# Cosine attention on one core: coarse and fine parts of a reciprocal on rows of their own, and half of an inversion one unit later

## The chip, the cores and the metric

The program runs on one core of a Trainium2 chip. The metric is the device time of one execution in microseconds (us). Engines are called as the profile calls them: PE is TensorE (PEld its weight loads), DVE is VectorE, ACT is ScalarE, POOL is GpSimd, SP is the engine that issues most transfers.

## The reference, cut to what matters

The program computes two transformer layers over 16 sequences of 256 tokens with 128 channels: softmax attention, a mixture of experts, a linear "cosformer" attention with 16 heads of 64, and a quantised feed-forward layer, each with a residual and a layer norm. The change lies in the cosformer attention:

```python
Qp, Kp = relu(x @ Wq + bq), relu(x @ Wk + bk)          # per head, 64 wide
V = x @ Wv + bv
# causal: step t sums over s <= t
num[t] = sum_s cos(pi/(2T) * (t - s)) * (Qp[t] . Kp[s]) * V[s]
den[t] = sum_s cos(pi/(2T) * (t - s)) * (Qp[t] . Kp[s])
out = num / max(den, 1e-6)
return out @ Wo + bo
```

(The reference writes this as a scan with a cosine and a sine state; since cos(a)cos(b) + sin(a)sin(b) = cos(a - b), the sums above are the same.)

## The kernel before, in words

The kernel is written engine by engine: each engine has its own list of instructions, in the order in which they are called in the source, and engines meet at semaphores. The cosformer stage takes one sequence ("batch", `b`, 16 of them) per step and overlaps three of them: step `b` projects sequence `b + 1`, scores sequence `b`, and finishes sequence `b - 1`. A step has 12 units `j`. The loop over steps is written out for the first and last ones and loops over four steps at a time between them (`over_sequences`).

On PE, function `cosformer` walks pairs of units. `project3(nxt, j)` (lines L1021 and L1028) makes the projections of the next sequence. `scores3(b, i)`, called at even units, makes two units' products of keys and queries in two PSUM banks (L1043); before it starts pair `i` it waits until DVE has taken both units of the pair before, since the banks are the same ones. `weigh3` (L1066, L1071) multiplies the weights with V into bank 4 and, with the constant `ones3`, sums the denominators into bank 5: head `r` of a group `g` sums into row `32 * r + g`, and the other rows of each block of 32 get zeros. `spread3(prev, v)` (L1086) takes the inverse denominators, which lie on 16 of 128 rows, to the rows of all the heads' channels by a product with the 0/1 matrix `spread_r`. Its operands are float32r, so the inverse is kept as a coarse part and a fine remainder (`recs[:, 0]` and `recs[:, 1]`) and both are multiplied with the same matrix, the second added to the first in PSUM. The pairs of `spread3` stand behind units 7 and 9 of the projections. `out_project3` (L1095) closes a step.

On DVE, function `cosformer` goes through the same 12 units. `weight3(b, j)` (L1533) multiplies unit `j` of the scores with the cosine table; it is what PE's `scores3` waits for. `invert3(prev, half)` clips the denominators (L1555, first half only), and then for 128 of 256 tokens inverts (L1557), rounds to the coarse part (L1560) and subtracts for the fine part (L1562). Both halves must be done before `spread3` starts. `divide3` (L1544) multiplies the numerators with what `spread3` left in PSUM. Between them stand `add_experts` (unit 5: L1468, L1473, L1477), `sum_moments` (unit 6) and `apply_sum` (unit 9) of the sequence two ahead, `add_bias3` (L1519, units 8 to 11), and `residual3` (L1571 to L1582) at the end. The last step has pieces of the next stage between its units (`beside`), and the last sequence's own inversion comes behind the loop.

The part of DVE's unit loop that the change touches:

```python
for j in range(UNITS):
    if b.valid():
        weight3(b, j)
...
    if j in (3, 4) and prev.valid():
        invert3(prev, j - 3)
    if 6 <= j < 10 and prev.valid():
        divide3(prev, j - 6)
```

Of the kernel before, what the change touches and what calls it, by code (L numbers as in the profile page):

```python
# [18 lines left out]
F32 = mybir.dt.float32  # L19
# [5 lines left out]
ALU = mybir.AluOpType  # L25
# [3 lines left out]
P = 128  # L29
D = 128  # L30
B, S = 16, 256
N = B * S
NT = N // P
# [7 lines left out]
NE, HID = 8, 512  # L41
EXP = NE + 1
HC = HID // P
H1, DH1 = 16, 64
# [7 lines left out]
HG = 4  # L52
# [53 lines left out]
def wait(eng, sem, value):  # L106

    if not isinstance(value, int) or value > 0:
        eng.wait_ge(sem, value)
# [56 lines left out]
def build(nc, t):  # L166
    ctx = ExitStack()
    with ctx:
        def sb(name, shape, dt=F32):
            return ctx.enter_context(nc.sbuf_tensor(name, shape, dt))  # L170

        def sem(name):
            return ctx.enter_context(nc.semaphore(name))


        bank = [ctx.enter_context(nc.psum_tensor(f"bank{i}", [P, 512], F32)) for i in range(8)]
# [21 lines left out]
        identb = sb("identb", [P, P], BF16)  # L198
        maskb = sb("maskb", [P, P], BF16)
        dtab = sb("dtab", [P, S])  # L200
        rank = sb("rank", [P, NE])
        wr = sb("wr", [P, NE])
        bparts = sb("bparts", [P, NS, BCOL], BF16)
        brem = sb("brem", [P, 2, BCOL])
# [27 lines left out]
        den3, rec3 = pieceB3(S), pieceB3(S)  # L232
# [3 lines left out]
        spread = pieceB3(8 * P).rearrange("p (c n) -> p c n", c=8)  # L236
# [14 lines left out]
        den_step = sem("den_step")  # L251
        spread_ready = sem("spread_ready")
        ones3 = sb("ones3", [P, HG, 32])
# [72 lines left out]
        spread_r = sb("spread_r", [P, 8, P], F32R)  # L326
        xt3 = sb("xt3", [P, 2, 2, S], F32R)
        recs = sb("recs", [P, 2, S], F32R)
# [298 lines left out]
        def _(pe):  # L627
# [448 lines left out]
            def spread3(b, v):  # L1076

                if v == 0:
                    pe.wait_ge(den_step, b.count(7, 7))

                    wait(pe, ln3_step, b.count(6, -5))

                wait(pe, att3_done, b.count(HG, v - 1))
                for i in range(2):
                    for part in range(2):
                        last = nc.tensor.matmul(bank[6 + v % 2][:, i * S:(i + 1) * S],  # L1086
                                                spread_r[:, 2 * v + i, :], recs[:, part, :],
                                                start=(part == 0), stop=(part == 1))
                last.then_inc(spread_ready, 1)

            def out_project3(b):
# [76 lines left out]
            transpose4(1)  # L1168
            up4(1)
            spread3(last_b, 0)  # L1170
            pe.wait_ge(hT_copied, 2)
            spread3(last_b, 1)
# [17 lines left out]
        def _(dve):  # L1190
# [3 lines left out]
            nc.vector.memset(ones3[:, :, :], 0.0).then_inc(ones_step, 1)  # L1194
            dve.wait_ge(ones_step, 1)
            for g in range(HG):
                nc.vector.memset(ones3[:, g, g:g + 1], 1.0)
            nc.vector.memset(epsc[:, :], EPS)
            nc.vector.memset(mhalf[:, :], -0.5).then_inc(consts, 1)

# [119 lines left out]
                return ap.rearrange("p (n o) -> p n o", o=1).to_broadcast([P, NT, NE])  # L1320

            logits = bank[2][:, 0:NT * NE].rearrange("p (n e) -> p n e", e=NE)
            ranks = rank[:, None, :].to_broadcast([P, NT, NE])

            dve.wait_ge(sc_ready, UNITS * B)
            dve.wait_ge(max_ready, UNITS * B)
# [195 lines left out]
            def weight3(b, j):  # L1522

                dve.wait_ge(s3_ready, b.count(UNITS, j + 1))
                half, odd, u, pairs = unit3(j)
                if j % 6 == 0:

                    wait(dve, num_ready, b.count(8, 4 * half - 4))
                if u == 2:
                    shape, tab = [P, 4, P], dtab[:, 0:P]  # L1530
                else:
                    shape, tab = [P, 2, S], dtab[:, :]
                nc.vector.tensor_tensor(ET3[:, j, :].rearrange("p (h q) -> p h q", h=shape[1]),  # L1533
                                        bank[2 + j % 2][:, :].rearrange("p (h q) -> p h q", h=shape[1]),
                                        tab[:, None, :].to_broadcast(shape), op=ALU.mult).then_inc(s3_taken, 1)
# [12 lines left out]
            def invert3(b, half):  # L1548

                q = slice(half * P, (half + 1) * P)  # L1550
                if half == 0:
                    dve.wait_ge(num_ready, b.count(8, 8))

                    wait(dve, spread_ready, b.count(HG, 0))
                    nc.vector.tensor_scalar(den3, bank[5][:, 0:S], 1e-6, None, ALU.max).then_inc(den_step, 1)  # L1555
                    dve.wait_ge(den_step, b.count(7, 1))
                nc.vector.reciprocal(rec3[:, q], den3[:, q]).then_inc(den_step, 1)  # L1557

                dve.wait_ge(den_step, b.count(7, 3 * half + 2))
                nc.vector.tensor_copy(recs[:, 0, q], rec3[:, q]).then_inc(den_step, 1)  # L1560
                dve.wait_ge(den_step, b.count(7, 3 * half + 3))
                nc.vector.tensor_tensor(recs[:, 1, q], rec3[:, q], recs[:, 0, q].bitcast(F32),  # L1562
                                        op=ALU.subtract).then_inc(den_step, 1)

            def residual3(b):
                dve.wait_ge(o3_ready, b.count(1, 1))
# [17 lines left out]
            def apply3(b):  # L1584
                dve.wait_ge(rstd3_step, b.count(2, 2))
                at = b.count(TPB)
                for i in range(TPB):
                    x = X[:, at + i, :] if b.fixed() else X[:, bass.ds(at + i, 1), :].rearrange("p o d -> p (o d)")
                    last = nc.vector.tensor_scalar(x, yres[:, i, :], mv[:, i, 0:1], rstd[:, i:i + 1],
                                                   ALU.subtract, ALU.mult)  # L1590
                last.then_inc(xn3_done, 1)

            def cosformer(b, beside={}):
                nxt, prev, prev2 = b.plus(1), b.plus(-1), b.plus(-2)
                for j in range(UNITS):
                    if j in beside:
                        beside[j]()
                    if b.valid():
                        weight3(b, j)
                    if j == 0 and prev2.valid():  # L1600
                        apply3(prev2)
                    if j in (3, 4) and prev.valid():
                        invert3(prev, j - 3)
                    if 6 <= j < 10 and prev.valid():
                        divide3(prev, j - 6)
                    if b.plus(2).valid():
                        if j == 5:
                            add_experts(b.plus(2))
                        if j == 6:
                            sum_moments(b.plus(2))  # L1610
                        if j == 9:
                            apply_sum(b.plus(2))
                    if j >= 8 and nxt.valid():
                        add_bias3(nxt, j - 8)
                if prev.valid():
                    residual3(prev)
# [3 lines left out]
            for n in range(FRONT, NBLK):  # L1620
                shared_sum(n)
            before_values()
            over_sequences(dve, -1, cosformer, end=B - 1)


# [553 lines left out]
def heads_dealt():  # L2179

    return np.arange(D).reshape(2, 2, HG, DK0).transpose(3, 1, 0, 2).reshape(D)


def constants():

    bf16 = mybir.dt.np(BF16)
    half = DK0 // 2
    inv = np.float32(10000.0) ** (np.float32(-2.0) * np.arange(half, dtype=np.float32) / np.float32(DK0))
    ang = np.arange(S, dtype=np.float32)[None, :] * inv[:, None]
    d = np.arange(P) % DK0  # L2190
    sign = np.where(d % 2 == 0, -1.0, 1.0)[:, None]
    rope = np.stack([np.cos(ang)[d // 2], sign * np.sin(ang)[d // 2]], 1).astype(np.float32)[heads_dealt()]
    at = np.arange(P)
    mask = np.where(at[None, :] <= at[:, None], 0.0, BIG).astype(bf16)
    ones = np.ones((NS, 4, 8 * S))
    sumb = np.stack([np.triu(np.ones((P, P)), 1), np.ones((P, P))], 1).astype(bf16)
    rows = np.concatenate([np.arange(TCOLS), P * np.arange(NT)]).astype(np.float32)
    number = (P * np.arange(NT)[None, :] + at[:, None] - ID0).astype(np.float16)
    table = np.broadcast_to(np.arange(P)[None, :, None], (P, P, PER)).astype(np.float16)
    keepm = np.ones((P, NE, NT + 1), np.float32)  # L2200
    keepm[:, :, 0] = 0.0
    moec = np.concatenate([np.broadcast_to(rows, (P, len(rows))), keepm.reshape(P, -1)], 1)
    apart = np.arange(S)[None, :] - at[:, None]
    dtab = np.where(apart >= 0, np.cos(np.pi / (2.0 * S) * apart), 0.0).astype(np.float32)
    spread = np.zeros((P, 8, P), np.float32)
    for h in range(H1):
        spread[32 * (h % 4) + h // 4, h // 2, DH1 * (h % 2):DH1 * (h % 2 + 1)] = 1.0
    rank = np.broadcast_to(np.arange(NE, 0, -1, dtype=np.float32), (P, NE))
    return {"rope": rope, "identf": np.eye(P, dtype=np.float32), "identb": np.eye(P).astype(bf16), "maskb": mask,
            "ones": ones.astype(bf16), "sumb": sumb, "table": table, "number": number, "moec": np.ascontiguousarray(moec), "dtab": dtab, "rank": np.ascontiguousarray(rank), "spread": spread}  # L2210

# [36 lines left out]
```

## Time and profile before

| | us |
|---|---|
| median of 3 runs (lowest, highest) | 1213.28 (1212.28, 1214.44) |
| the profiled execution's own time | 1209.49 |
| its span, first to last instruction | 1207.7 |
| PE busy | 1078.6 (89%) |
| DVE busy | 716.9 (59%) |
| POOL busy | 450.1 (37%) |
| ACT busy | 432.4 (36%) |
| mean granted clock of PE, as a share of 2.4 GHz | 0.951 |

The cosformer steps take the stretch from about 607 us to 1126 us of the span. How to read the rows further down: the windows give busy time of each engine in a stretch; the chain of waits goes back from the last instruction to what released each one, so its pieces add up to the time; the timeline lists instructions of an engine in order, with the idle time before them and who ended it in brackets. A duration of a PE row holds the modelled tail of its last product, so that two neighbours overlap a little; differences between starts do not have that.

### The profile page before, as it was taken

The page shows a single profiled execution, that of the slowest core. Times are in us where ns is not written, and L with a number is a line of the kernel's source. Part 1 is how long each engine was busy: PE and PEld are TensorE (multiplying, and loading weights), DVE is VectorE, ACT ScalarE, POOL GpSimd, SP SyncE. Part 2 cuts the span into 40 slices and gives each one's busy share as a digit, 9 for nine tenths or more (in the row PEclk, how much of TensorE's full clock was granted, in tenths as well). Part 3 has the DMA queues.
Part 4 walks back from the last instruction along what each step waited for, and adds up shares of the span by engine and source line. Part 5 has one row for each costly group of instructions (what it writes and reads, how often), then busy time and mean ns, then how long its engine had stood idle before and what let it go on. Part 6 is the DMA issues. An engine that isn't in the chain of part 4 may idle for free.

```text
span 1207.7 us, 27360 instructions
## 1 busy us (share of the span) xinstructions
PE 1078.6 (89%) x9673; PEld 809.6 (67%) x9696; DVE 716.9 (59%) x1738; ACT 432.4 (36%) x919; POOL 450.1 (37%) x881
## 2 busy tenths in 40 slices
PE   2678888888899999999889999989999999997996
PEld 1345555545678888888767777777776777775775
DVE  2668888883293444444345656656656666556652
ACT  1156666665441222332532222222222222220364
POOL 3157667765362344431431222222222122201264
PEclk7689999997598999999999999999999999998999
DMA  4755444423211111112200000000000000000001
GB/s 109 161 133 126 93 91 90 85 48 92 72 34 49 49 52 53 54 52 40 92 12 8 10 10 10 10 12 10 10 10 8 5 10 11 10 1 1 1 27 44
DMA packets 56708, 54.21 MB, mean 45 GB/s; under 512 B 8255, under 2 KB 47551, under 8 KB 56583
## 3 DMA queue, kind: packets, MB, share of 16 engines
q1 hardware_dynamic: 46074, 38.95, 13.8%
q0 software_dynamic: 4320, 8.86, 3.0%
q10 hardware_dynamic: 6192, 4.74, 1.4%
q8 instruction: 81, 1.33, 0.5%
q14 instruction: 41, 0.34, 0.1%
HBM read 36.96 MB, written 15.56 MB: 43 GB/s over the span
## 4 chain that ended last, share of the span: by engine, by line
PE 73%; DVE 14%; issue 4%; DMA 4%; ACT 2%; POOL 1%; ACTq 0%; SPq 0%; DVEq 0%; POOLq 0%
PE bank L1043 8%; PE bank L1066 8%; PE bank L1021 6%; PE bank L957 6%; PE bank L1095 5%; PE bank L934 5%; PE bank L1028 5%; DVE nm L1227 4%; PE bank L1071 4%; PE bank L723 3%; PE bank L944 3%; PE bank L1086 3%; PE bank L1142 2%; PE bank L1152 2%; DVE arenaB L1557 2%
## 5 line engine op out<-in xcount | busy, mean ns | idle before, releaser
L1533 DVE TENSOR_TENSOR ET<-bank,dtab 128x512 f32<-128x512 f32 x192 | 129.5, 683 | 110.5 <-PE bank L1043 110.1
L1227 DVE TENSOR_REDUCE nm<-bank 128x2 f32<-128x512 f32 (+1 forms) x192 | 123.2, 683 | 47.1 <-PE bank L684 46.3
L1722 ACT ACTIVATE ET<-bank 128x512 f32<-128x512 f32 x192 | 110.2, 597 | 93.9 <-PE bank L703 90.4
L1043 PE MATMUL bank<-arenaA 64*128 64x128 f32 (+1 forms) x1024 | 111.1, 346 | 24.4 <-DVE ET L1533 24.4
L1021 PE MATMUL bank<-xt,wqkv 128*128 128x256 f32 x768 | 120.3, 297 | 11.6 <-POOL xt L2121 5.2
L1021 PEld LDWEIGHTS bank<-xt,wqkv 128*128 128x128 f32 x768 | 98.8, 191 | 35.5 <-issue 22.5
L1858 ACT ACTIVATE arenaB<-bank 128x512 f32<-128x512 f32 x62 | 37.2, 599 | 237.4 <-PE bank L1071 230.0
L2058 POOL DMA_INDIRECT spare<-x,idx x71 | 67.4, 949 | 116.4 <-PE bank L922 95.3
L1043 PEld LDWEIGHTS bank<-arenaA 64*128 64x128 f32 x1024 | 75.9, 187 | 48.2 <-issue 19.0
L1869 ACT ACTIVATE arenaA<-bank,bq 128x256 f32<-128x256 f32 x128 | 60.9, 476 | 113.9 <-PE bank L1021 113.9
L1066 PE MATMUL bank<-ET,arenaC 128*64 128x256 f32 (+1 forms) x1024 | 98.6, 335 | 0.0
L1958 POOL TENSOR_SCALAR_AFFINE_SELECT ET<-ET 128x256 f32<-128x256 f32 (+1 forms) x192 | 92.7, 483 | 0.0
L1066 PEld LDWEIGHTS bank<-ET,arenaC 128*64 128x64 f32 x1024 | 64.1, 138 | 29.1 <-issue 2.7
L679 PE MATMUL bank<-arenaA 48*128 48x256 bf16 (+1 forms) x512 | 40.1, 258 | 45.8 <-DVE nm L1227 30.2
L957 PE MATMUL bank<-w,arenaB 128*128 x568 | 78.8, 282 | 0.0
L1443 DVE CAST xsT<-bank 128x128 fp32r<-128x128 f32 x71 | 20.7, 292 | 95.0 <-PE bank L922 95.0
L1953 POOL TENSOR_TENSOR beat<-mhalf 128x1 f32<-128x1 f32 x192 | 41.0, 213 | 89.0 <-ACT ET L1722 88.8
L957 PEld LDWEIGHTS bank<-w,arenaB 128*128 128x128 f32 x568 | 69.0, 192 | 0.9
L2089 POOL DMA_INDIRECT lead<-y,idxs x64 | 62.1, 970 | 17.3 <-issue 17.3
L1828 ACT ACTIVATE spare<-bank 128x128 f32<-128x128 f32 x71 | 19.7, 278 | 127.9 <-PE bank L957 127.9
L2095 POOL TENSOR_TENSOR veps<-mv,epsc 128x2 f32<-128x2 f32 x16 | 3.0, 189 | 161.7 <-DVE mv L1487 161.7
L1028 PE MATMUL bank<-wqkv,xt 128*128 128x512 f32 x192 | 61.2, 428 | 0.5 <-ACT arenaA L1869 0.2
(223 smaller groups left out, 2219.0 us busy)
## 6 DMA issues: line engine op xcount, KB each, us to landing
scr<-arenaC SPq DMA_DIRECT2D x16, 384.0 KB, 3.0
arenaA<-scr SPq DMA_DIRECT2D x32, 192.0 KB
y<-spare SPq DMA_DIRECT2D x71, 64.0 KB
arenaA<-scr SPq DMA_DIRECT2D x32, 128.0 KB
w<-in_w ACTq DMA_DIRECT2D x16, 256.0 KB, 4.9
arenaC<-in_xT SPq DMA_DIRECT2D x16, 128.0 KB, 2.8
arenaA<-scr SPq DMA_DIRECT2D x32, 64.0 KB
x<-X SPq DMA_DIRECT2D x4, 512.0 KB, 5.4
```

What stands on the lines that cost most here:

```text
L957: last = nc.tensor.matmul(out, hidT[:, k % 2, c * P:(c + 1) * P], w2[:, bass.ds(e, 1), c, :].rearrange("p o d -> p (o d)"), start=False, s ...
L1021: last = nc.tensor.matmul(ps[:, k * S:(k + 1) * S], wqkv[v][:, k, j * P:(j + 1) * P], x[:, u, :], start=(n == 0), stop=(n == 2))
L1028: last = nc.tensor.matmul(ps[:, :], x[:, u, i * P:(i + 1) * P], wqkv[v][:, 2, half * 512:(half + 1) * 512], start=(n == 0), stop=(n == 2))
L1043: last = nc.tensor.matmul(bank[2 + odd][:, n * n_q:(n + 1) * n_q], QK[rows, b.rem % 2, 1, pair, k0:k0 + P], QK[rows, b.rem % 2, 0, pair, k ...
L1066: last = nc.tensor.matmul(bank[4][rows, (r // 2) * S + k * P:(r // 2 + 1) * S], Vc[:, b.rem % 2, k, h, :], w, start=(k == 0 and r < 2), st ...
L1227: nc.vector.tensor_reduce(out, bank[2 + i % 2][:, :].rearrange("p (h k) -> p h k", k=keys), axis=AX.X, op=ALU.max, negate=True).then_inc(m ...
L1533: nc.vector.tensor_tensor(ET3[:, j, :].rearrange("p (h q) -> p h q", h=shape[1]), bank[2 + j % 2][:, :].rearrange("p (h q) -> p h q", h=sh ...
L1722: nc.scalar.activation(ET[:, 3 * g + u, :], bank[i % 2][:, :], ACT.Exp, scale=DK0 ** -0.5).then_inc(exp_done, 1)
L1869: nc.scalar.activation(QK[:, nxt.rem % 2, k, j, :], bank[j % 2][:, k * S:(k + 1) * S], ACT.Relu, bias=bias[:, j:j + 1]).then_inc(relu_done, 1)
L1958: nc.gpsimd.affine_select(out=e, in_=e, compare_op=ALU.is_ge, fill=zero, base=0, pattern=[[0, n], [1, P]], channel_multiplier=-1).then_inc ...
L2058: nc.gpsimd.indirect_dma_start(xs[:, k % 4, :], None, x1[:, :], bass.IndirectOffsetOnAxis(ap=idx[:, k:k + 1], axis=0)).then_inc(xs_in[k % ...
L2089: nc.gpsimd.indirect_dma_start(yg[:, slot, k * TPB + i, :], None, y1[:, :], bass.IndirectOffsetOnAxis(ap=idxs[:, slot, k, i:i + 1], axis=0 ...
```

## The change

It has two parts. In the first, `ones3` gets a second column of ones per group, so that each denominator is summed into two rows of bank 5, `32 * r + g` and `32 * r + 4 + g`; the clip, the inversion and the rounding run on all 128 rows as before. The third operation of the inversion becomes a `scalar_tensor_tensor`: coarse part times a per-row factor plus the inverse. The factor (a ninth column of the constant `rank`) is 0 except on the second rows, where it is -1. So `recs[:, 1]` holds the coarse part on the first rows and the fine part on the second. The matrix `spread` has ones on both rows, and `spread3` multiplies once per 256 columns in place of twice. In the second part, the second half of the inversion is called at unit 5 in place of unit 4, behind `weight3(b, 5)`.

```diff
-        rank = sb("rank", [P, NE])
+        rank = sb("rank", [P, NE + 1])
...
                 for i in range(2):
-                    for part in range(2):
-                        last = nc.tensor.matmul(bank[6 + v % 2][:, i * S:(i + 1) * S],
-                                                spread_r[:, 2 * v + i, :], recs[:, part, :],
-                                                start=(part == 0), stop=(part == 1))
+                    last = nc.tensor.matmul(bank[6 + v % 2][:, i * S:(i + 1) * S], spread_r[:, 2 * v + i, :],
+                                            recs[:, 1, :], start=True, stop=True)
...
             for g in range(HG):
-                nc.vector.memset(ones3[:, g, g:g + 1], 1.0)
+                for row in (g, HG + g):
+                    nc.vector.memset(ones3[:, g, row:row + 1], 1.0)
...
-                nc.vector.tensor_tensor(recs[:, 1, q], rec3[:, q], recs[:, 0, q].bitcast(F32),
-                                        op=ALU.subtract).then_inc(den_step, 1)
+                nc.vector.scalar_tensor_tensor(recs[:, 1, q], recs[:, 0, q].bitcast(F32), rank[:, NE:NE + 1], rec3[:, q],
+                                               op0=ALU.mult, op1=ALU.add).then_inc(den_step, 1)
...
-                    if j in (3, 4) and prev.valid():
-                        invert3(prev, j - 3)
+                    if j in (3, 5) and prev.valid():
+                        invert3(prev, j // 2 - 1)
...
     for h in range(H1):
-        spread[32 * (h % 4) + h // 4, h // 2, DH1 * (h % 2):DH1 * (h % 2 + 1)] = 1.0
-    rank = np.broadcast_to(np.arange(NE, 0, -1, dtype=np.float32), (P, NE))
+        for row in (h // 4, HG + h // 4):
+            spread[32 * (h % 4) + row, h // 2, DH1 * (h % 2):DH1 * (h % 2 + 1)] = 1.0
+    fine = np.where(at % 32 // HG == 1, -1.0, 0.0)
+    rank = np.concatenate([np.broadcast_to(np.arange(NE, 0, -1), (P, NE)), fine[:, None]], 1).astype(np.float32)
```

DVE's order, in a step of the loop, from the end of the first half of the inversion to the start of `add_experts`, before (L1562 ends a half, L1533 is `weight3` of units 4 and 5, L1557 to L1562 between them is the second half, L1468 opens `add_experts`; the register rows compute wait values):

```order
L1562 TENSOR_TENSOR recs<-arenaB,recs 128x128
L1524 REGISTER_ALU
L1533 TENSOR_TENSOR ET<-bank,dtab 128x512
L1557 RECIPROCAL arenaB<-arenaB 128x128
L1559 REGISTER_ALU
L1560 CAST recs<-arenaB 128x128
L1561 REGISTER_ALU
L1562 TENSOR_TENSOR recs<-arenaB,recs 128x128
L1524 REGISTER_ALU
L1533 TENSOR_TENSOR ET<-bank,dtab 128x512
L109 REGISTER_ALU
L1468 ISA
```

The same place with the change (its lines are one less: L1561 is the third operation, L1532 `weight3`):

```order
L1561 SCALAR_TENSOR_TENSOR recs<-recs,rank,arenaB 128x128
L1523 REGISTER_ALU
L1532 TENSOR_TENSOR ET<-bank,dtab 128x512
L1523 REGISTER_ALU
L1532 TENSOR_TENSOR ET<-bank,dtab 128x512
L1556 RECIPROCAL arenaB<-arenaB 128x128
L1558 REGISTER_ALU
L1559 CAST recs<-arenaB 128x128
L1560 REGISTER_ALU
L1561 SCALAR_TENSOR_TENSOR recs<-recs,rank,arenaB 128x128
L109 REGISTER_ALU
L1467 ISA
```

The two `weight3` now stand next to each other, and the second half of the inversion stands between them and `add_experts`.

PE's order in the same step, from `project3` of unit 6 to `weigh3` of the step's own sequence, before (L1043 is `scores3` of units 6 and 7, L1086 both calls of `spread3`):

```order
L1021 MATMUL bank<-xt,wqkv 128x256 x6
L109 REGISTER_ALU
L1043 MATMUL bank<-arenaA 128x256 x4
L109 REGISTER_ALU
L1021 MATMUL bank<-xt,wqkv 128x256 x6
L1079 REGISTER_ALU
L109 REGISTER_ALU
L1086 MATMUL bank<-recs,spread_r 128x256 x8
L109 ISA
L1066 MATMUL bank<-ET,arenaC 64x256 x4
```

and with the change:

```order
L1021 MATMUL bank<-xt,wqkv 128x256 x6
L109 REGISTER_ALU
L1043 MATMUL bank<-arenaA 128x256 x4
L109 REGISTER_ALU
L1021 MATMUL bank<-xt,wqkv 128x256 x6
L1079 REGISTER_ALU
L109 REGISTER_ALU
L1085 MATMUL bank<-recs,spread_r 128x256 x4
L109 ISA
L1066 MATMUL bank<-ET,arenaC 64x256 x4
```

The order is the same; 8 products of `spread3` became 4, here and at the second such place of each step.

## Rows read from the trace of the kernel before

**Rows 1.** The page: busy us of each engine (share of the span) xinstructions.
```profile
PE 1078.6 (89%) x9673; PEld 809.6 (67%) x9696; DVE 716.9 (59%) x1738; ACT 432.4 (36%) x919; POOL 450.1 (37%) x881
```

**Rows 2.** Windows: stretch, its length, busy us (instructions) by engine, granted clock, DMA share, GB/s.
```profile
850.00:875.00 25.00, 25.00 (x239) 19.21 (x240) 13.73 (x30) 6.54 (x15) 6.85 (x13) 1.00 0.05 12
...
1100.00:1125.00 25.00, 20.21 (x194) 14.76 (x191) 15.45 (x38) 1.79 (x3) 1.48 (x3) 0.86 0.00 1
```

**Rows 3.** Chain of waits, one step of the loop (start us, us, what).
```profile
840.82 1.11 PE bank L1043 x16
...
842.57 0.95 DVE arenaB L1557
...
844.01 0.69 DVE ET L1533
...
844.75 1.13 PE bank L1043 x8
...
846.79 0.95 PE bank L1086 x8
...
852.83 0.94 PE bank L1086 x8
```

**Rows 4.** Timeline of PE, the same step (start us, us, instruction, [idle before <- releaser]).
```profile
841.84 1.69 PE L1021 MATMUL bank<-xt,wqkv 128*128 128x256 f32 x12
844.75 1.13 PE L1043 MATMUL bank<-arenaA 64*128 64x256 f32 x8 [1.22 <-DVE ET L1533]
...
850.80 1.13 PE L1043 MATMUL bank<-arenaA 64*128 64x256 f32 x8
```

**Rows 5.** Timeline of PE, first step, where no sequence is being inverted yet.
```profile
614.38 1.70 PE L1021 MATMUL bank<-xt,wqkv 128*128 128x256 f32 x12
616.00 1.13 PE L1043 MATMUL bank<-arenaA 64*128 64x256 f32 x8
```

**Rows 6.** Timeline of DVE, the same first step.
```profile
614.49 1.29 DVE L1533 TENSOR_TENSOR ET<-bank,dtab 128x512 f32<-128x512 f32 x2 [1.43 <-PE bank L1043]
```

**Rows 7.** Timeline of DVE, the step of rows 3 and 4.
```profile
841.96 0.69 DVE L1533 TENSOR_TENSOR ET<-bank,dtab 128x512 f32<-128x512 f32 x1
...
844.61 0.16 DVE L1468 COPY gs<-gsel 128x4 f32 x1
...
845.97 0.68 DVE L1533 TENSOR_TENSOR ET<-bank,dtab 128x512 f32<-128x512 f32 x1
847.36 0.69 DVE L1544 TENSOR_TENSOR arenaB<-arenaB,bank 128x512 f32<-128x512 f32 x1 [0.70 <-PE bank L1086]
847.96 0.48 DVE L1483 BATCH_NORM_STATS2 bst<-yres 128x6 f32<-128x128 f32 x2
...
848.70 0.66 DVE L1533 TENSOR_TENSOR ET<-bank,dtab 128x512 f32<-128x512 f32 x1
```

**Rows 8.** Timeline of PE: first and last of 14 such waits, one per step.
```profile
645.77 1.13 PE L1043 MATMUL bank<-arenaA 64*128 64x256 f32 x8 [1.31 <-DVE ET L1533]
...
1076.37 1.13 PE L1043 MATMUL bank<-arenaA 64*128 64x256 f32 x8 [1.31 <-DVE ET L1533]
```

**Rows 9.** Lines L1562, L1473, L1557, L1197: count, ns min/median/max, first and last start.
```profile
L1562 DVE TENSOR_TENSOR recs<-arenaB,recs x32: 291/293/295, 642.6 to 1137.7; 128x128 fp32r<-128x128 f32 x32
...
L1473 DVE SCALAR_TENSOR_TENSOR yres<-lead,gs,X x32: 344/348/353, 585.0 to 1043.9; 128x128 f32<-128x128 f32 x32
...
L1557 DVE RECIPROCAL arenaB<-arenaB x32: 941/949/954, 641.4 to 1136.4; 128x128 f32<-128x128 f32 x32
...
L1197 DVE MEMSET ones<- x4: 59/59/59, 4.6 to 4.6; 128x1 f32 x4
```

**Rows 10.** Timeline of PE, the last step (the sequence behind it is not projected).
```profile
1110.52 2.08 PE L1043 MATMUL bank<-arenaA 64*128 64x256 f32 x8 [4.79 <-DVE ET L1533]
1112.53 1.84 PE L1086 MATMUL bank<-recs,spread_r 128*128 128x256 f32 x8
```

**Rows 11.** Chain of waits behind the loop: first of the last sequence's two groups.
```profile
1139.61 0.94 PE bank L1086 x8
```

More of the change, by code:

```diff
@@ L1322, in _ @@
             logits = bank[2][:, 0:NT * NE].rearrange("p (n e) -> p n e", e=NE)
-            ranks = rank[:, None, :].to_broadcast([P, NT, NE])
+            ranks = rank[:, None, 0:NE].to_broadcast([P, NT, NE])
             dve.wait_ge(sc_ready, UNITS * B)
```

## The prediction

> **What bounds the kernel now.** I read the page first: PE is busy for 89% of the span and DVE for 59% [rows 1], so the question is whether PE's own work and PE's own waits change. Next the windows: in the cosformer steps PE is busy without a gap in whole windows, at full clock (granted 1.00, that is 2.4 GHz), while DVE is busy for 13.73 of 25 us [rows 2]. Then the chain of waits over one step. It runs along PE from piece to piece, and leaves PE once per step: behind `scores3` of units 4 and 5 it goes over to DVE, to the second half of the inversion and to `weight3` of unit 5, and comes back to PE at 844.75 [rows 3]. PE's timeline shows the same as 1.22 us of idle time ahead of `scores3` of units 6 and 7, ended by L1533 [rows 4]. There are 14 such waits, one in each step from the second to the fifteenth, from 1.22 to 1.31 us [rows 8]. So a step's length is PE's work plus this one wait, and the change touches both.
>
> **Part one: the wait.** What PE loses is more exact by starts than by the idle entry. In the step shown the pair of projections starts at 841.84 and `scores3` at 844.75, 2.91 us later [rows 4]. In the first step, where no inversion stands in DVE's queue, the same pair takes 1.62 us from start to start [rows 5]. The loss is 2.91 - 1.62 = 1.29 us. There DVE does the two `weight3` back to back, 614.49 to 615.78 [rows 6], and PE goes on at 616.00 with no idle entry [rows 5]: that is the order which the change makes for every step.
>
> With the change, `weight3` of unit 5 can start at 842.57, where the inversion's second half began [rows 3]. With 0.69 us of its own it ends at 843.26, and PE hears of it about 0.05 us later (844.70 to 844.75 before), at 843.31. PE asks for it at 841.84 + 1.62 = 843.46. That leaves 0.15 us, so I let the whole wait go: 14 x 1.29 = **18.1 us**.
>
> **What is late next.** The second half now stands ahead of `add_experts`, of `weight3` of units 6 and 7 and of `divide3`. It starts 0.60 us behind `weight3` (844.01 to 844.61 [rows 3, 7]), at 843.17, and is 844.01 - 842.57 = 1.44 us long [rows 3]; so `add_experts` starts at 844.61, the same as before. All of DVE up to `weight3` of unit 7 then keeps its old times or gains: unit 6 at 845.97, `divide3` 0.60 later, at 846.6 (before it idled 0.70 for `spread3`, until 847.36), `sum_moments` at 847.2, unit 7 another 0.74 later at 847.9, done at 848.6 [rows 7]. PE asks for unit 7 at 843.46 + (850.80 - 844.75) - 0.47 = 849.04 [rows 4], with 0.47 from part two. That leaves about 0.4 us. `spread3` wants the inverse at 843.46 + (846.79 - 844.75) = 845.5 [rows 3], and has it at 844.7. Behind unit 7 DVE waits for PE again, so nothing carries over to the next step. Both margins are thin, 0.15 and 0.4 us, and they are what the sum hangs on.
>
> **Part two: half of the products.** Per step the chain has two groups of eight, 0.95 and 0.94 us [rows 3], so 0.118 us for one product. Four go from each group: 0.945 us per step, 14 x 0.945 = **13.2 us**. No other engine covers these; the chain passes through them.
>
> The Trainium skill, "TensorE: Matmul & The Clock Gate", section "Back-to-back issue gap", gives N / 2.4 + 2.5 ns between isolated products, an estimate of 109 ns for 256 columns. By it 128 products are 14.0 us, by the rows 128 x 0.118 = 15.1; the sum would be 1.1 us smaller. I take the rows, which hold what the stream with its weight loads really takes.
>
> **The last step and the last sequence.** In the last step PE's wait is 4.79 us [rows 10] since pieces of the next stage stand in DVE's queue too; the half inversion in it is still 1.44 us, which goes. Its first group of eight takes 1.84 us [rows 10], in a window whose granted clock is 0.86 on average [rows 2], so a part of it ran at the lower level (1.2 GHz). Half of it is 0.9; for the second group I take half of 0.95. From 1.44 + 0.9 + 0.5 = 2.8 I take off 0.4, since what moves up into the slow stretch may run slow too: **2.4 us**. The last sequence's inversion stands behind the loop in one piece and does not move; its two groups of eight (0.94 [rows 11]) lose **0.9 us**.
>
> **What is added.** A `scalar_tensor_tensor` in place of a subtraction, 32 times. At the same shape the trace has 348 ns for it on other operands against 293 [rows 9]: 0.055 us more for each half, inside the margins of 0.15 and 0.4. I cost it at nothing, covered by PE's projections; without that cover it is 28 x 0.055 = 1.5 us. Its far end is the dearest DVE row of this shape, the inversion's 949 ns [rows 9]; I stay with 348, which is the same operation. Four more one-column memsets of 59 ns at the start [rows 9]: at most 0.24 us, taken as nothing in the sum and kept in the range. The ninth column of a small constant, and the sums for a second row, which go along in products of the same shape, cost nothing.
>
> **Sum:** 18.1 + 13.2 + 2.4 + 0.9 = 34.6, and I forecast **34.5 us less**. On the profiled execution that is 1209.49 - 34.5 = 1175.0. That execution lies 3.8 us below the median of the runs, 1213.28, and the forecast stands to the median: **1178.8 us**.
>
> **Rivals.**
> *The margins are too thin (R2).* If the new operation takes up to 949 ns, each half grows by 0.66 us. The first half then makes `weight3` of unit 5 late by 0.66 - 0.15 = 0.5 us, and at unit 7, with both halves longer, 1.32 - 0.5 - 0.4 = 0.4 more comes: 0.9 per step, 14 x 0.9 = 13 us, 1192. Halfway, 6.5 us are lost: 1185. For it: the margins are fractions of an operation. Against: rows of the same operation at 348, and a first step that passes with DVE in just this order [rows 5, 6].
>
> *PE isn't what sets the step (R3).* Then the products that go were filling time that something else sets, and only the waits go: 18.1 + 1.44 = 19.5, 1193.8. For it: weight loads, PE's other measure, are busy for only 19.21 of 25 us where the products show 25.00 [rows 2]. Against: the chain finds no other releaser in a step [rows 3]. The Trainium skill, "Perfetto Trace Analysis", section "Identifying the Most-Contended Engine", calls matmul busy time a bad measure and takes weight loads instead; by that rule PE has 23% to spare in that window, and this rival is what would follow.
>
> *DVE takes the step over (R4, slower).* The second half now holds up `weight3` of unit 7, and with it `scores3` of units 8 and 9. A step gives back 1.29 + 0.945 = 2.2 us, so the change becomes a loss when DVE's run from unit 5 to unit 7 grows by more than 0.4 + 2.2 us and what the end gains, 3.3 / 14: 2.8 us per step. At 3.2 us it is 14 x 0.6 - 3.3 = 5 us slower, 1218. For it: the run holds `add_experts`, which needs gathered rows, and `divide3`, which needs PE. Against: in this run no idle entry shows but the 0.70 us for `spread3` [rows 7], which comes earlier now, and the operation added would have to take five times its row.
>
> *The change doing nothing* is excluded by the two orders: products and place are as described.
>
> **Numbers.** A difference of 0.2%, 2.4 us, is about what a measurement of this kernel can tell from none. Chances: forecast 0.76 (1173 to 1181), R2 0.13 (1181 to 1192), R3 0.06 (about 1194), R4 0.03 (1218), and 0.02 for waits that come back in full elsewhere and leave the time within 0.2%. So faster 0.95, same 0.02, slower 0.03. The range starts at 1173: the profiled execution less 36.5, which is the sum with the last step's 2.8, its 2.08 us of `scores3` [rows 10] back at 1.13, and 0.5 for the waits longer than 1.22. It ends at 1188, in R2, with half of its loss and 2 to 3 us for the spread of the runs and the cheaper product.
>
> **What would show it.** On PE: `spread3` 128 times in place of 256; a pair of projections followed by `scores3` 1.6 us after its start in all steps, with no idle entry by L1533's successor; and shorter steps: from the first wait to the last it was (1076.37 - 645.77) / 13 = 33.1 us per step [rows 8], with the loop's own stops in it, and should be 33.1 - 2.2 = 30.9. On DVE: the new operation at 0.35 us, and the two `weight3` next to each other. Wrong it is if an idle entry ahead of `scores3` of units 6 or 8 of more than 0.2 us stands in every step (R2, or R4 from 2.8 us on), or if `scores3` follows on time and the steps are still longer than 31.5 us by that count (R3).

## The result and the profile after

The changed kernel takes **1182.32 us** (median of 4 runs, 1181.08 to 1187.83) beside 1213.86 us for the kernel before (4 runs); the ratio is 0.9754, 95% interval 0.9727 to 0.9782, so 26 to 33 us less. The forecast was 1178.8 us in a range of 1173 to 1188. The profiled execution takes 1181.08 us, with a span of 1179.2 us beside 1207.7: 28.5 us less.

The page, busy time of each engine, beside [rows 1]:

```profile
PE 1070.0 (91%) x9568; PEld 799.7 (68%) x9568; DVE 716.8 (61%) x1742; ACT 432.4 (37%) x919; POOL 450.4 (38%) x881
```

PE is busy for 8.6 us less and DVE for the same time, yet the span is 28.5 us shorter: most of what went was time in which PE stood still. (The products that went are 128 x 0.118 = 15.1 us by the rows; that PE's busy time fell by less goes with more of its work at the lower clock, below.) PE's timeline in one step shows both parts. The columns are those of [rows 4].

```profile
831.66 1.70 PE L1021 MATMUL bank<-xt,wqkv 128*128 128x256 f32 x12
833.29 1.14 PE L1043 MATMUL bank<-arenaA 64*128 64x256 f32 x8
834.36 0.98 PE L1021 MATMUL bank<-xt,wqkv 128*128 128x256 f32 x6
835.17 0.64 PE L1085 MATMUL bank<-recs,spread_r 128*128 128x256 f32 x4
...
838.88 1.13 PE L1043 MATMUL bank<-arenaA 64*128 64x256 f32 x8
```

`scores3` starts 833.29 - 831.66 = 1.63 us behind the pair of projections (2.91 in [rows 4], 1.62 in [rows 5]) and has no idle entry. From there to the next `scores3` it is 5.59 us, where it was 6.05: 0.46 less, four products of `spread3`. The same step on DVE, from the first half's new operation (L1561) to `weight3` of unit 7, beside [rows 7]:

```profile
831.51 0.35 DVE L1561 SCALAR_TENSOR_TENSOR recs<-recs,rank,arenaB 128x128 fp32r<-128x128 f32 x1
831.78 1.29 DVE L1532 TENSOR_TENSOR ET<-bank,dtab 128x512 f32<-128x512 f32 x2
832.99 0.94 DVE L1556 RECIPROCAL arenaB<-arenaB 128x128 f32<-128x128 f32 x1
...
834.22 0.35 DVE L1561 SCALAR_TENSOR_TENSOR recs<-recs,rank,arenaB 128x128 fp32r<-128x128 f32 x1
834.49 0.16 DVE L1467 COPY gs<-gsel 128x4 f32 x1
...
835.86 0.69 DVE L1532 TENSOR_TENSOR ET<-bank,dtab 128x512 f32<-128x512 f32 x1
836.46 0.68 DVE L1543 TENSOR_TENSOR arenaB<-arenaB,bank 128x512 f32<-128x512 f32 x1
...
837.79 0.66 DVE L1532 TENSOR_TENSOR ET<-bank,dtab 128x512 f32<-128x512 f32 x1
```

The two `weight3` stand back to back and are done at 833.07, 0.22 us ahead of PE's `scores3`. `divide3` (L1543) follows unit 6 at once; its wait for `spread3` [rows 7] is gone.

Where the 28.5 us come from, by differences between starts (L1095 before and L1093 after are `out_project3`, which closes a step):

| stretch | before, us | after, us | difference |
|---|---|---|---|
| span's start to the first step | 607.02 | 607.31 | +0.29 |
| first step (no inversion in it) | 23.54 | 25.08 | +1.54 |
| start of the second step to its `out_project3` | 29.40 | 27.08 | -2.32 |
| 13 more steps, two of them with a turn of the loop | 430.39 | 404.64 | -25.75 |
| last step | 31.72 | 30.42 | -1.30 |
| to the last sequence's `out_project3` | 22.85 | 21.89 | -0.96 |
| the rest | 62.78 | 62.78 | 0.00 |

An ordinary step went from 32.79 to 30.58 us, 2.21 less, as forecast (1.29 + 0.945). Thirteen of those would be 28.7; the row says 25.75. The missing 3 us lie in the two steps with a turn of the loop, that is the jump back to its start. PE's timeline of the kernel before at the first turn, then that of the changed kernel:

```profile
791.15 3.74 PE L1095 MATMUL bank<-wo,arenaB 128*128 128x128 f32 x32
796.79 0.97 PE L1021 MATMUL bank<-xt,wqkv 128*128 128x256 f32 x6 [1.91 <-issue]
797.69 1.13 PE L1043 MATMUL bank<-arenaA 64*128 64x256 f32 x8
...
826.16 3.73 PE L1095 MATMUL bank<-wo,arenaB 128*128 128x128 f32 x32
```

```profile
781.79 3.74 PE L1093 MATMUL bank<-wo,arenaB 128*128 128x128 f32 x32
787.34 1.00 PE L1021 MATMUL bank<-xt,wqkv 128*128 128x256 f32 x6 [1.81 <-issue]
788.27 2.08 PE L1043 MATMUL bank<-arenaA 64*128 64x256 f32 x8
790.28 1.54 PE L1021 MATMUL bank<-xt,wqkv 128*128 128x256 f32 x6
...
815.95 3.74 PE L1093 MATMUL bank<-wo,arenaB 128*128 128x128 f32 x32
```

Both stop for nearly two microseconds at the loop's branch. Before, `scores3` behind it took its usual 1.13 us; after, 2.08. The windows of the changed kernel (columns as in [rows 2]) show why: the granted clock is 0.50, the lower level of 1.2 GHz, for some three microseconds.

```profile
787.00:788.00 1.00, 0.66 (x5) 0.67 (x6) 0.31 (x3) 0.00 (x0) 0.53 (x2) 1.00 0.07 16
788.00:789.00 1.00, 1.00 (x7) 0.75 (x7) 0.00 (x0) 0.54 (x2) 0.76 (x4) 0.57 0.03 8
789.00:790.00 1.00, 1.00 (x8) 0.54 (x4) 0.00 (x0) 0.29 (x1) 0.97 (x1) 0.50 0.00 0
790.00:791.00 1.00, 1.00 (x5) 0.72 (x4) 0.50 (x1) 0.00 (x0) 0.73 (x1) 0.50 0.24 70
...
792.00:793.00 1.00, 1.00 (x15) 0.76 (x12) 0.30 (x1) 0.00 (x0) 0.69 (x2) 1.00 0.16 37
```

So a turn cost 35.01 - 32.79 = 2.2 us over an ordinary step before, and 34.16 - 30.58 = 3.6 us after; the second turn 2.0 and 3.7. The first step's +1.54 us is the same thing, behind a wait of 2.07 us that both kernels have; the wait of 2.10 us at the start of the second step was not followed by the lower clock:

```profile
607.31 1.62 PE L1021 MATMUL bank<-xt,wqkv 128*128 128x256 f32 x6 [2.07 <-ACT spread_r L1880]
...
632.39 0.98 PE L1021 MATMUL bank<-xt,wqkv 128*128 128x256 f32 x6 [2.10 <-POOL xt L2120]
```

Whether the lower clock belongs to the change was the first open question.

### The profile page after: what moved, and what is told of

The parts are those of the page before. It is cut to its first block, busy times and chain, and to the rows that moved or that the text cites. A ratio compares the mean times of both kernels' runs of the same rounds, so it can differ in the third digit from the quotient of the medians.

```text
span 1179.2 us, 27131 instructions
## 1 busy us (share of the span) xinstructions
PE 1070.0 (91%) x9568; PEld 799.7 (68%) x9568; DVE 716.8 (61%) x1742; ACT 432.4 (37%) x919; POOL 450.4 (38%) x881
## 4 chain that ended last, share of the span: by engine, by line
PE 77%; DVE 10%; DMA 5%; issue 4%; ACT 2%; POOL 1%; SPq 0%; DVEq 0%; ACTq 0%; POOLq 0%
PE bank L1021 9%; PE bank L1043 9%; PE bank L1066 8%; PE bank L957 6%; PE bank L1093 5%; PE bank L1028 5%; PE bank L1071 4%; PE bank L934 4%; DVE nm L1226 4%; PE bank L723 3%; PE bank L944 3%; PE bank L1140 2%; PE bank L1150 2%; DMA maxscr<-nmt 2%; PE bank L932 2%
## 5 line engine op out<-in xcount | busy, mean ns | idle before, releaser
L1532 DVE TENSOR_TENSOR ET<-bank,dtab 128x512 f32<-128x512 f32 x192 | 128.3, 683 | 93.4 <-PE bank L1043 93.0
L1021 PE MATMUL bank<-xt,wqkv 128*128 128x256 f32 x768 | 122.9, 302 | 11.3 <-POOL xt L2120 5.2
L1021 PEld LDWEIGHTS bank<-xt,wqkv 128*128 128x128 f32 x768 | 101.3, 196 | 36.0 <-issue 18.9
L1043 PE MATMUL bank<-arenaA 64*128 64x128 f32 (+1 forms) x1024 | 113.4, 352 | 5.6 <-DVE ET L1532 5.6
L1066 PE MATMUL bank<-ET,arenaC 128*64 128x256 f32 (+1 forms) x1024 | 99.5, 338 | 0.0
L1043 PEld LDWEIGHTS bank<-arenaA 64*128 64x128 f32 x1024 | 77.2, 191 | 29.2 <-issue 13.8
L1066 PEld LDWEIGHTS bank<-ET,arenaC 128*64 128x64 f32 x1024 | 64.6, 139 | 29.2 <-issue 3.2
```

The source lines that it names most:

```text
L1021: last = nc.tensor.matmul(ps[:, k * S:(k + 1) * S], wqkv[v][:, k, j * P:(j + 1) * P], x[:, u, :], start=(n == 0), stop=(n == 2))
L1043: last = nc.tensor.matmul(bank[2 + odd][:, n * n_q:(n + 1) * n_q], QK[rows, b.rem % 2, 1, pair, k0:k0 + P], QK[rows, b.rem % 2, 0, pair, k ...
L1066: last = nc.tensor.matmul(bank[4][rows, (r // 2) * S + k * P:(r // 2 + 1) * S], Vc[:, b.rem % 2, k, h, :], w, start=(k == 0 and r < 2), st ...
```

## Experiments

**One part alone.** The first two kernels separate the parts: the late half with the old spread, and the one-pass spread with the half at its old place.

```diff
# a_late_half, against the kernel before
-                    if j in (3, 4) and prev.valid():
-                        invert3(prev, j - 3)
+                    if j in (3, 5) and prev.valid():
+                        invert3(prev, j // 2 - 1)
```

> The kernel before with the second part alone: the inversion's second half at unit 5, the spread still in two passes. If a step is PE's work plus the one wait, the wait goes in 14 steps (14 x 1.29) and in the last step (up to 1.4): about 19 us less than before, steps of 31.5 us (from 32.8), and no idle entry of PE ahead of scores3 of units 6 and 7. If the wait comes back ahead of units 8 and 9 (DVE's run now being longer), less than 10 us. Where the clock falls behind a stop of PE, up to 3 us less of it is seen.

Measured: 1191.58 us beside 1211.66 for the kernel before (ratio 0.983, 0.9786 to 0.9874), 20 us less. Its closing products, two steps in a row, on PE's timeline:

```profile
690.22 3.74 PE L1095 MATMUL bank<-wo,arenaB 128*128 128x128 f32 x32
721.72 3.74 PE L1095 MATMUL bank<-wo,arenaB 128*128 128x128 f32 x32
```

A step is 31.50 us, 1.29 less than 32.79, and no wait stands ahead of `scores3` in any of the 14 steps. The wait did not come back elsewhere.

```diff
# b_one_pass, against the changed kernel
-                    if j in (3, 5) and prev.valid():
-                        invert3(prev, j // 2 - 1)
+                    if j in (3, 4) and prev.valid():
+                        invert3(prev, j - 3)
```

> The changed kernel with its first part alone: one pass of the spread, the second half at unit 4 as before. If PE sets the step: 128 products of 0.118 us go, 15 us, less 0.1 us per step for the longer operation that now lies in the wait (1.4): 13 to 15 us less than before, steps of 31.9 to 32.0 us, the wait ahead of units 6 and 7 still there and about 1.3 to 1.4 us long. If something else than PE sets the step (the products only filled time), 0 to 3 us.

Measured: 1201.53 us (ratio 0.9911, 0.9882 to 0.994), 10 us less, under the 13 to 15 expected; its interval reaches from 7 to 14. The steps are what was expected:

```profile
694.70 3.74 PE L1093 MATMUL bank<-wo,arenaB 128*128 128x128 f32 x32
713.38 1.14 PE L1043 MATMUL bank<-arenaA 64*128 64x256 f32 x8 [1.27 <-DVE ET L1532]
726.62 3.74 PE L1093 MATMUL bank<-wo,arenaB 128*128 128x128 f32 x32
```

31.92 us here, 32.0 in others: 0.8 to 0.87 less than 32.79, of which the wait, now 1.27 to 1.37 us with the longer operation inside it, gives back up to 0.15. The products are worth their row time. The shortfall lies elsewhere, as far as the trace tells: the cosformer steps of this execution began at 610.65 us, 3.6 us later than in the traced execution of before (607.02), in stages that the edit does not touch, and its first turn was followed by the lower clock, 1.5 us. Without these two the traced execution, 8.3 us shorter than that of before, would be 13.4 us shorter. Whether the other five runs had the same is not known. The rival in which something else than PE sets the step is out. The two parts add: 20 and 10, and 30 together.

**Is the low clock chance or the change's?** The changed kernel again, unaltered.

> The changed kernel once more, unaltered, for the clock of PE behind the two stops at the loop's turn (1.8 and 2.0 us idle, then 4 us at the lower level in the trace of the change, at neither stop in the trace of before). If it is chance of one execution, some of the places differ this time (the stop at the first step, the two turns); if it belongs to the change, both turns show 0.5 granted again and the first step may or may not. Time 1181 to 1184 us either way.

Measured: 1182.06 us (ratio 0.9718, 0.9654 to 0.9782). Its two turns, on PE's timeline:

```profile
782.65 3.74 PE L1093 MATMUL bank<-wo,arenaB 128*128 128x128 f32 x32
788.47 1.06 PE L1021 MATMUL bank<-xt,wqkv 128*128 128x256 f32 x6 [2.09 <-issue]
817.10 3.74 PE L1093 MATMUL bank<-wo,arenaB 128*128 128x128 f32 x32
...
908.84 3.74 PE L1093 MATMUL bank<-wo,arenaB 128*128 128x128 f32 x32
...
942.98 3.74 PE L1093 MATMUL bank<-wo,arenaB 128*128 128x128 f32 x32
```

3.9 and 3.6 us over an ordinary step: both turns with low clock again, and the first step too. By itself that favours the change as the cause. The other kernels have more to say. Seven of the ten traces have PE's loop, 14 turns: eight cost 3.4 to 3.9 us over an ordinary step and six 2.0 to 2.4. Kernel a had one of each, b one of each, and the two kernels e and f below one of each; before none of two, the change and c four of four. The first step, the same code in all ten behind the same wait of 2.07 us, took 23.5 us five times and 25.1 us five times, in kernels with and without the change (h, a kernel before with an edit elsewhere, 25.06). So the low clock behind such a stop comes and goes between executions of kernels that do the same there. That four of four fell on the change can be chance, the more so since the two turns of one execution need not be independent of each other, and these are two executions. That the change makes it likelier is not excluded. The mean granted clock, which every run has, traced or not, leans that way: its median is 0.944 in the eight runs of the change (the four above and c's four) and 0.949 in 26 runs of before, by an estimate (2 x (1 - clock) x span) 132 and 124 us at the lower level. In which stage the difference lies these runs don't tell.

One of c's timed runs took 1170.83 us, with no trace of its own. Its mean granted clock was 0.952, where the other three had 0.944: by the same estimate 112 us at the lower level beside 132, which would be 10 of the 11 us if PE was busy throughout. So the change, too, can run with less of it.

**Without the stop.** PE's loop written out.

```diff
# d_pe_written_out, against the changed kernel
-            over_sequences(pe, 0, cosformer, end=B)
+            for k in range(B):
+                cosformer(Batch(k // 4, k % 4))
```

> The changed kernel with PE's loop over the steps written out, DVE, ACT and POOL still looping. If the idle entry at each turn (1.8 to 2.0 us) is PE's own branch, both go, and with them the low clock behind them: 2 x 1.9 to 2 x 3.4, so 4 to 7 us less than the change. If it is the fetch of instructions that are new to PE, written out code has the stop elsewhere and the time stays within 2 us.

Measured: 1174.93 us (ratio 0.9694, 0.9651 to 0.9737), 7.1 us less than c. The first turn on PE's timeline:

```profile
782.04 3.74 PE L1093 MATMUL bank<-wo,arenaB 128*128 128x128 f32 x32
792.36 1.13 PE L1043 MATMUL bank<-arenaA 64*128 64x256 f32 x8 [0.74 <-DVE ET L1533]
813.46 3.74 PE L1093 MATMUL bank<-wo,arenaB 128*128 128x128 f32 x32
```

The turn costs 31.42 - 30.58 = 0.84 us in place of 3.6 to 3.9, and what is left waits for DVE. The stop belonged to PE's own jump back: the written-out code, new to PE at every step, shows no such stop.

**The same on the kernel before**, to see whether the stops alone are worth as much there.

```diff
# h_before_pe_written_out, against the kernel before
-            over_sequences(pe, 0, cosformer, end=B)
+            for k in range(B):
+                cosformer(Batch(k // 4, k % 4))
```

> The kernel before with PE's loop written out. A turn cost it 2.0 to 2.2 us over an ordinary step, with the clock at full level behind it. If the low clock behind the turns belongs to the change, only the stops go here: 4 us less than before. If it is chance of where in time a stop falls, runs of before have it too and 4 to 7 us go, as in the changed kernel.

Measured: 1209.5 us (10 runs) beside 1213.1 (17 runs), ratio 0.9974, 0.9945 to 1.0003. 3.6 us less at the middle, but the interval reaches from 7 us less to none, so it does not decide whether the low clock is chance or the change's. Its trace shows the turns at 33.72 - 32.88 = 0.84 us, 1.2 to 1.4 us less than in before, and the other steps at 32.86 to 32.91 us, 0.1 longer than in before, which takes about 1 us back.

**All four engines written out.**

```diff
# g_all_written_out, against the changed kernel
-    for b in range(first, 2):
-        step(Batch(b // 4, b % 4))
-    loops = (B - 4) // 4
-    with eng.Fori(0, loops) as i:
-        for r in range(4):
-            step(Batch(i, 2 + r).plus(0))
-    for b in range(2 + 4 * loops, end):
-        step(Batch(b // 4, b % 4))
+    for b in range(first, end):
+        step(Batch(b // 4, b % 4))
```

> The changed kernel with the loop over steps written out on all four engines. PE's own written out took 7 us off and left an idle entry of 0.7 us ended by DVE at each turn; if that is DVE's branch, it goes too, about 1.5 us: 1173 to 1174 us, all steps 30.6 us. If the longer streams of four engines cost fetches, 1175 us and more, with new idle entries in the steps that were looped.

Measured: **1171.68 us** (6 runs, 1169.88 to 1178.26; ratio 0.9668, 0.9637 to 0.9698), below both kernels of the case. Every step from the third to the fourteenth is 30.58 us, at the former turns too:

```profile
780.33 3.74 PE L1087 MATMUL bank<-wo,arenaB 128*128 128x128 f32 x32
810.91 3.74 PE L1087 MATMUL bank<-wo,arenaB 128*128 128x128 f32 x32
```

Its last step is 28.13 us, 2.3 shorter than that of the change: there the clock held through the first `scores3` behind the wait, as the two kernels' timelines show (first g, then the change). g's traced execution is 5.1 us shorter than d's. The turns' waits for DVE, which went, are 1.6 us of this; another 1.6 lie in the last step (29.72 us in d) and 1.5 in the first (25.07 and 23.53), both by the clock, in steps that were written out before. So a part of g's lead over d may be chance.

```profile
1072.49 1.13 PE L1037 MATMUL bank<-arenaA 64*128 64x256 f32 x8 [3.41 <-DVE ET L1526]
1073.91 1.17 PE L1079 MATMUL bank<-recs,spread_r 128*128 128x256 f32 x4 [0.28 <-DVE recs L1555]
1075.01 2.69 PE L1060 MATMUL bank<-ET,arenaC 128*64 128x256 f32 x16
```

```profile
1082.86 2.08 PE L1043 MATMUL bank<-arenaA 64*128 64x256 f32 x8 [3.40 <-DVE ET L1532]
1084.86 1.22 PE L1085 MATMUL bank<-recs,spread_r 128*128 128x256 f32 x4
1086.01 2.74 PE L1066 MATMUL bank<-ET,arenaC 128*64 128x256 f32 x16
```

**How thin are the margins?** One more inversion, into a tile of its own, in the first or in the second half. The result is unused; nothing is left out.

```diff
# e_first_half_longer (half == 0) and f_second_half_longer (half == 1), against the changed kernel
+        extra = sb("extra", [P, P])
...
+                if half == 0:
+                    nc.vector.reciprocal(extra[:, :], den3[:, q])
                 nc.vector.reciprocal(rec3[:, q], den3[:, q]).then_inc(den_step, 1)
```

> The changed kernel with one more inversion of 0.95 us (into a spare tile) in the first half, so DVE reaches weight3 of units 4 and 5 about 0.97 us later. In the trace of the change weight3 of unit 5 is done at 833.07 and PE starts scores3 at 833.29, a margin of 0.2 us. If that margin is all there is: 0.75 to 0.85 us of idle PE ahead of scores3 of units 6 and 7 in each of 14 steps, steps of 31.3 to 31.4 us (from 30.58), and 10 to 12 us more than the change. If there is slack that was not seen: steps of 30.6.

Measured: 1189.05 us (ratio 0.981, 0.9775 to 0.9845), 7 us more than the change took, under the 10 to 12 expected. The wait is back where it was before the change:

```profile
688.83 3.74 PE L1094 MATMUL bank<-wo,arenaB 128*128 128x128 f32 x32
706.80 1.14 PE L1044 MATMUL bank<-arenaA 64*128 64x256 f32 x8 [0.56 <-DVE ET L1533]
720.04 3.74 PE L1094 MATMUL bank<-wo,arenaB 128*128 128x128 f32 x32
```

Steps are 31.21 to 31.34 us, 0.63 to 0.76 more, as expected; but the first step and the second turn ran at full clock in this trace and at the lower one in that of the change, which is 3 us the other way. DVE gives the added operation 0.86 us (in f's trace, below, from its start to that of the next), so the margin was 0.1 to 0.23 us. The forecast's 0.15, less 0.055 for the longer operation, was about right.

> The same extra inversion in the second half, which stands behind weight3 of unit 5. In the trace of the change weight3 of unit 7 is done at 838.45 and scores3 of units 8 and 9 starts at 838.88, a margin of 0.4 us, in another step 0.3. By the rival in which DVE takes the step over there: 0.55 to 0.7 us idle ahead of scores3 of units 8 and 9 in each step, none ahead of units 6 and 7, steps of 31.1 to 31.3 us, 8 to 10 us more than the change. If the second half has the room of a whole unit: steps of 30.6.

Measured: 1188.8 us (ratio 0.9806, 0.9766 to 0.9846), 6.5 more than the change, under the 8 to 10 expected; the steps, 31.11 to 31.32 us, are as expected, and the clock's 3 us are as in e. But the wait stands at another place than expected. PE's timeline, then DVE's, of one step:

```profile
709.66 0.98 PE L1022 MATMUL bank<-xt,wqkv 128*128 128x256 f32 x6
710.94 0.71 PE L1086 MATMUL bank<-recs,spread_r 128*128 128x256 f32 x4 [0.30 <-DVE recs L1564]
...
714.71 1.13 PE L1044 MATMUL bank<-arenaA 64*128 64x256 f32 x8
```

```profile
708.30 0.94 DVE L1558 RECIPROCAL extra<-arenaB 128x128 f32<-128x128 f32 x1
709.16 0.90 DVE L1559 RECIPROCAL arenaB<-arenaB 128x128 f32<-128x128 f32 x1
...
710.35 0.35 DVE L1564 SCALAR_TENSOR_TENSOR recs<-recs,rank,arenaB 128x128 fp32r<-128x128 f32 x1
```

`spread3` itself waits for the inverse, 0.29 to 0.39 us of idle entry in 12 of the 14 steps and 0.11 in the first and the last of them (in the step shown 1.28 us from the projection's start, where it was 835.17 - 834.36 = 0.81 in the change, so 0.47 in all), and `scores3` of units 8 and 9 has no wait behind it, since PE has been held up already. The margin of `spread3` was thus 0.86 - 0.47 = 0.4 us.

## Why the prediction was right, and where it was off

The sign and the mechanism are shown: the bound (PE's own work plus one wait per step), the wait gone for 1.29 us per step (a), the products gone for their row time (b), both adding to 2.21 (the change), and the margins thin but enough (e, f). The new operation took 350 ns against the 348 taken. R2, R3 and R4 did not come.

The range held, but in part by luck. The time, 1182.32 us, lies in the stretch that the chances gave to R2 (1181 to 1192), and the range reached that far for R2's sake and for the spread of the runs. R2's sign, an idle entry ahead of `scores3` in every step, is absent: what filled that room was the clock (the first point below). It shows in the prediction's own count of a step, too: (1064.11 - 659.47) / 13 = 31.1 us where 30.9 was expected, with the two turns in it.

The prediction drew R3 from the Trainium skill, "Perfetto Trace Analysis", section "Identifying the Most-Contended Engine", which judges TensorE's headroom by weight loads (and by the share of peak arithmetic) in place of matmul busy time. Here the measurement decides against the 23% to spare that were read from it: four products fewer shortened PE's stretch by 0.46 us of 0.47. R3 did not follow from that section as firmly as the prediction has it: it ranks engines by how busy they are, and by weight loads, too, PE stands ahead of DVE (19.21 and 13.73 of 25 us [rows 2]). The Trainium skill's price for a product, an estimate of 109 ns by "TensorE: Matmul & The Clock Gate", section "Back-to-back issue gap", stands beside 0.46 / 4 = 0.115 us here.

Three sizes were off.

- **The base.** The forecast subtracted from one profiled execution in which PE kept its full clock behind the first step's stop and behind both turns. The sum left the loop's turns and the first step as they were in it. In the change's execution three stops were followed by the lower level: +1.54 in the first step, +1.4 and +1.7 us at the turns, 4.6 us in all, which is most of the 6.1 us between the forecast for that execution (1175.0) and its time (1181.08). The forecast for the median stood 3.8 us higher for the spread between runs, and was 3.5 us off.
- **The last step**, put at 2.4 us, gave 1.30. I took off 0.4 for work that moves up into slow time; in the trace `weigh3` (L1066) moved in whole and took 2.74 us, 1.2 more than its usual 1.52. The first `spread3` gave 0.6 in place of 0.9, since its four products, too, ran at the lower clock. In g the same step gave 31.72 - 28.13 = 3.6. And the kernel before has no one size there either: the step took 31.72 us in its own trace and 30.31 in h. The size hangs on where the clock falls.
- **The margin at `spread3`**, put at 0.8 us, was 0.4. I read PE's request from the chain, where a piece starts when its predecessor's modelled tail ends (846.79 in [rows 3]), in place of the instruction's own start (846.63), took the inverse's end without the full operation (0.35), and let PE hear of it after 0.09 us, where in f it started 0.23 to 0.24 us behind that end. And I held the later margin, at units 8 and 9, to be the thinner one. Neither mattered for the time; for a slightly longer inversion it would have.

The last sequence's 0.9 us was 0.96.

## What to carry to other kernels

Where the bound engine waits once per step for another, look at what stands in that engine's queue ahead of the piece waited for and is itself wanted later; moving it behind costs nothing as long as each of the things it now delays has a margin, and each of these margins is to be read from starts of instructions, not from pieces of the chain. If two products with the same stationary matrix accumulate a coarse and a fine part, and rows of the contraction are idle, put both parts on rows and multiply once. A loop's branch on the bound engine is a stop like any other: written out, the two turns here were worth 7 us on PE alone and 10 on all four engines, with what the clock adds by chance in it, beside 31 for the change itself; in the kernel before it was 3.6 us, not clear of none. And before a forecast is taken from one trace, look behind each stop of the bound engine whether that trace kept its clock there.

## What the runs showed of the hardware that was not expected

At the loop's turns and in the first step, a stop of PE of 1.6 to 2.1 us was followed by the lower clock in about half of the cases (8 of 14 turns, 5 of 10 first steps), and then cost about 1.5 us on top of itself (25.1 and 23.5 us for the first step; a turn cost 1.8 us beyond its idle entry where the clock was low and 0.3 where it was not). The length of the stop alone does not decide: the stop at the start of the second step, 2.09 to 2.11 us, was followed by it in none of the ten traces, that of 2.24 to 2.25 us in the last step in eight. The idle waits of 1.22 to 1.37 us, 14 in each of before, b and h, never were. What decides stays open.

The time of a run goes with its granted clock. Of 26 runs of the kernel before, the six up to 1209.5 us have a mean of 0.951 to 0.956, the four from 1217.7 us on one of 0.938 to 0.944.

An inversion that stands behind another and does not wait for it starts 0.86 us after it (f), where the next operation behind an inversion that it waits for starts 0.97 to 0.99 us later in before and 0.93 behind the second of f's two.
